# The second model's norms and feed-forward network run inside the third model's projection loop

### What does this kernel compute?

```python
# end of the second model, per node
h = _ln(conv + x, g1, b1)
ffn = jax.nn.gelu(h @ Wf1 + bf1, approximate=False) @ Wf2 + bf2      # 128 -> 512 -> 128
x = _layernorm(x + _ln(ffn + h, g2, b2))
# start of the third model
q = (x @ Wq_w + Wq_b)[dst]
Wk1, Wk2, Wk3 = jnp.split(Wk_w, 3, axis=0)
h_rel = W_r.mean(axis=-1)                                            # W_r: 32 x 128 x 128
k_node = x @ Wk1
proj = jnp.einsum('nd,rdo->nro', x, W_r)                             # 32 products per node
```

### What was edited?

The first four blocks lose their stages. One block remains. Its VectorE and ScalarE norms work on two tiles (three for the first group) instead of 25. The tile loop is written out instead of being a hardware loop; within turn `i` the network runs for tile `i + 3`, the first norm on tiles up to `i + 6`, and the second and third norm on tiles up to `i + 3`. TensorE places the network's products between the eight of the projection. The copy of each tile by GpSimd ahead of the transpose is gone, and ScalarE now copies both transposes out of PSUM. The network's weights are kept in another buffer (`KEPT`), and there is one buffer `hT`, `gT` and one PSUM bank for each of the network's steps instead of five.

```diff
-                norms.norm(dve, H, over(FW, 0, [NT, D]), RWS[:, 0, :], RWS[:, 1, :])
...
-                    with dve.Fori(0, NT // 5) as i:
...
-                    norms.norm(dve, HID, over(FW, 0, [NT, D]), RWS[:, 2, :], RWS[:, 3, :])
-                    s_v.link(dve, dve.tensor_tensor(X[:, :, :], X[:, :, :], HID, ALU.add))
-                    norms.norm(dve, X[:, :, :], over(FW, 0, [NT, D]))
...
+                    def enter(a, b):
+                        norm(H[:, a:b, :], ("in", a), RWS[:, 0, :], RWS[:, 1, :])
...
+                    def leave(a, b):
+                        dve.wait_ge(s_add.sem, b)
+                        hid, x = HID[:, a:b, :], X[:, a:b, :]
+                        norm(hid, ("hid", a), RWS[:, 2, :], RWS[:, 3, :])
+                        v.link(dve, dve.tensor_tensor(x, x, hid, ALU.add))
+                        norm(x, ("out", a))
...
+                    for i in range(NT):            # VectorE
+                        for n in (0, 2, 4):
+                            copy(i, n)
+                        keys(i)
+                        copy(i, 6)
+                        if i + FIRST < NT:
+                            add(i + FIRST)
+                        if i % 2 and i + 2 < NT:
+                            leave(i + 2, i + 4)
+                        if i % 2 == 0 and i + 5 < NT:
+                            enter(i + 5, i + 7)
...
+                    for i in range(NT):            # TensorE
+                        f = i + FIRST
+                        pe.wait_ge(s_v.sem, ready[i])
+                        if f < NT:
+                            turn_h(f)
+                        turn(("x", i), X[:, i, :])
+                        pe.wait_ge(s_xt.sem, turned["x", i])
+                        product(i, 0)
+                        product(i, 1)
+                        if f < NT:
+                            up(f)
+                        product(i, 2)
+                        product(i, 3)
+                        keys(i)
+                        product(i, 4)
+                        product(i, 5)
+                        if f < NT:
+                            down(f)
+                        product(i, 6)
+                        product(i, 7)
...
+                    for i in range(NT):            # ScalarE
+                        if i + FIRST < NT:
+                            column(("h", i + FIRST), hT, ("x", i))
+                        column(("x", i), xT, ("x", i))
+                        copy(i, 1)
+                        copy(i, 3)
+                        if i + FIRST < NT:
+                            gelu(i + FIRST)
+                        copy(i, 5)
+                        act.wait_ge(s_kept.sem, i + 1)
+                        act.dma_start(target[i, :, :, D:2 * D], bc(KEY, 1, TYPES)).then_inc(s_sent.sem, 16)
+                        copy(i, 7)
+                        if i % 2 and i + 2 < NT:
+                            root(("hid", i + 2))
+                            root(("out", i + 2))
+                        if i % 2 == 0 and i + 5 < NT:
+                            root(("in", i + 5))
```

More of the change, by code:

```diff
@@ L1818, in layer1 @@
             aggregate("l1g", HD, True)
[L1821 to L1844, removed]
-                    norms.norm(dve, H, over(FW, 0, [NT, D]), RWS[:, 0, :], RWS[:, 1, :])
-                @block.scalar
-                def _(act):
-                    norms.roots(act)
@@ L1939, in layer2, with bank @@
             M = TYPES + 4
+            RWS = over(KEPT, 0, [4, D])
+            WF1 = over(KEPT, 512, [4 * D])
+            WF2 = over(KEPT, 1024, [4, D])
+            BF1 = over(KEPT, 1536, [4])
+            BF2 = over(KEPT, 1600, [D], F32, 1)
+            H = ACC[:, :, 0:D]
+            FIRST = 3
+            scratch = over(TT, 1024, [FIRST, D])
+            xT, hT = over(TT, 1408, [P]), over(TT, 1536, [P])
+            gT = over(TT, 1664, [4, P])
+            mean, var = over(TT, 2200, [FIRST]), over(TT, 2204, [FIRST])
+            stages = [over(FW, 1024, [4, 512]), over(FW, 1024 + 2048, [4, 512])]
+            KEY = over(FW, 5500, [D])
+            qt = QT[:, 0:NT * LQ].rearrange("p (t q) -> p t q", q=LQ)
+            WRF = WR.rearrange("p r o -> p (r o)")
+            target = d_msg[:, :].rearrange("(t p r) o -> t p r o", p=P, r=TYPES)
             sem = Phase()
-            s_l, s_v, s_pe, s_id = sem("l2w_l"), sem("l2w_v"), sem("l2w_pe"), sem("l2w_id")
+            s_l, s_w, s_id, s_v, s_a = sem("l2w_l"), sem("l2w_w"), sem("l2w_id"), sem("l2w_v"), sem("l2w_a")
             s_r, = sem.rows_moved(1)
+            s_t, s_xt, s_up, s_g, s_dn, s_add = (sem("ffn" + x) for x in ("_t", "_xt", "_up", "_g", "_dn", "_add"))
+            s_prep, s_prepc = sem("l2w_prep"), sem("l2w_prepc")
+            s_pe, s_c, s_key = sem("pr_pe"), [sem(f"pr_c{h}") for h in range(2)], sem("pr_key")
+            s_st, s_kept, s_sent = [sem(f"pr_st{h}") for h in range(2)], sem("pr_kept"), sem("pr_sent")
+            ready, entered, rooted, roots = {}, {}, {}, []
+            turned, moved_in = {}, {}
+            def bank(n):
+                return PS[:, n % 2 + 2 * (n // 2 % 2), :]
             with sem.block() as block:
@@ L1945, in _ @@
                 def _(sp):
+                    for n, w in enumerate(("g1", "b1", "g2", "b2")):
+                        s_l.inc(sp.dma_start(RWS[:, n, :], rows_of("L1_gnn_" + w)), 16)
+                    s_l.inc(sp.dma_start(WF1, A["L1_gnn_Wf1"][:, :]), 16)
+                    s_l.inc(sp.dma_start(WF2, A["L1_gnn_Wf2"].rearrange("(c p) d -> p c d", p=P)), 16)
+                    s_l.inc(sp.dma_start(BF1, A["L1_gnn_bf1"].rearrange("(c p) -> p c", p=P),
+                                         allow_slow_non_contiguous=True), 16)
+                    s_l.inc(sp.dma_start(BF2, row_of("L1_gnn_bf2")), 16)
                     s_id.inc(sp.dma_start(RID.bitcast(I32), A["L2_gnn_rule_ids"].rearrange("(p a) -> p a", a=1)), 16)
@@ L1951, in _ @@
                                    (BQ, A["L2_gnn_Wq_b"].rearrange("(p a) -> p a", a=1))):
-                        s_l.inc(sp.dma_start(t, src), 16)
-                    s_l.wait(sp)
+                        s_w.inc(sp.dma_start(t, src), 16)
+                    for i in range(NT):
+                        for m in range(2):
+                            for h in range(2):
+                                sp.wait_ge(s_c[h].sem, i * 4 + 2 * m + 2)
+                            sp.dma_start(target[i, :, m * 16:(m + 1) * 16, 0:D],
+                                         stages[m].rearrange("p a (r o) -> p (a r) o", o=D)).then_inc(s_st[m].sem, 16)
+                    for s in (s_st[0], s_st[1], s_sent):
+                        sp.wait_ge(s.sem, NT * 16)
                 @block.gpsimd
@@ L1965, in _ @@
                     v = s_v
[L1966 to L1977, removed]
+                    def norm(x, name, gamma=None, beta=None):
+                        n = x.shape[1]
+                        mu, va = mean[:, 0:n], var[:, 0:n]
+                        v.link(dve, dve.tensor_reduce(mu, x, AX.X, ALU.add))
+                        v.link(dve, dve.tensor_scalar(mu, mu, 1.0 / D, None, ALU.mult))
+                        v.link(dve, dve.tensor_tensor(x, x, bc(mu, 2, D), ALU.subtract))
+                        v.link(dve, dve.tensor_tensor(scratch[:, 0:n, :], x, x, ALU.mult))
+                        v.link(dve, dve.tensor_reduce(va, scratch[:, 0:n, :], AX.X, ALU.add))
+                        v.link(dve, dve.tensor_scalar(va, va, 1.0 / D, 1e-5, ALU.mult, ALU.add))
+                        roots.append(name)
+                        rooted[name] = (v.n, va)
+                        dve.wait_ge(s_a.sem, len(roots))
+                        v.link(dve, dve.reciprocal(va, va))
+                        v.link(dve, dve.tensor_tensor(x, x, bc(va, 2, D), ALU.mult))
+                        if gamma is not None:
+                            v.link(dve, dve.tensor_tensor(x, x, bc(gamma, 1, n), ALU.mult))
+                            v.link(dve, dve.tensor_tensor(x, x, bc(beta, 1, n), ALU.add))
@@ new lines, in enter @@
+                    def enter(a, b):
+                        norm(H[:, a:b, :], ("in", a), RWS[:, 0, :], RWS[:, 1, :])
+                        for f in range(a, b):
+                            entered[f] = v.n
+                    def leave(a, b):
[4 more added lines that the diff above has]
+                        norm(x, ("out", a))
+                        for f in range(a, b):
+                            ready[f] = v.n
@@ new lines, in add, with copy @@
+                    def add(f):
+                        dve.wait_ge(s_dn.sem, f + 1)
+                        dve.tensor_tensor(HID[:, f, :], H[:, f, :], PS[:, 7, 0:D], ALU.add).then_inc(s_add.sem, 1)
+                    def copy(i, n):
+                        if i:
+                            dve.wait_ge(s_st[n // 4].sem, i * 16)
+                        dve.wait_ge(s_pe.sem, i * 8 + n + 1)
```

(203 more changed lines are left out.)

### Where does the old version spend its time?

One profiled execution on the slowest core, in us unless ns is written; L12 is line 12 of the kernel. 1 busy time (PEld: TensorE's weight loads), 2 busy tenths in 40 slices (PEclk: granted clock), 3 DMA queues, 4 the chain that ended last, 5 costly groups with the idle time before them and its releaser, 6 DMA issues. The chain is left out here.

```text
span 9843.0 us, 131662 instructions
## 1 busy us (share of the span) xinstructions
PE 5044.3 (51%) x26043; PEld 4146.1 (42%) x26044; DVE 6748.6 (69%) x15119; ACT 2695.7 (27%) x6155; POOL 5024.6 (51%) x5134
## 2 busy tenths in 40 slices
PE   0110145555658888575555555363444465444456
PEld 0110125455535667465224444263444364444445
DVE  9969946666745666775326666777777777777777
ACT  5512225555631222143111111131111142111133
POOL 0037767777766777400017777004777602777710
PEclk9555556666656776688785666695555587555568
DMA  0002222222245676473785555372344374344446
GB/s 13 0 16 50 50 52 51 50 51 50 52 42 171 206 204 204 122 239 97 219 250 154 155 155 156 98 247 70 100 100 100 80 233 135 99 100 101 100 147 208
DMA packets 1095233, 1163.86 MB, mean 118 GB/s; under 512 B 121430, under 2 KB 852351, under 8 KB 1095155
## 3 DMA queue, kind: packets, MB, share of 16 engines
q1 hardware_dynamic: 774467, 670.06, 22.2%
q0 software_dynamic: 187936, 413.32, 18.6%
q10 hardware_dynamic: 132752, 79.71, 2.8%
HBM read 775.30 MB, written 387.30 MB: 118 GB/s over the span
## 5 line engine op out<-in xcount | busy, mean ns | idle before, releaser
L1108 PE MATMUL psum<-sb_qt,sb_fw 128*128 x6688 | 1710.6, 431 | 1798.7 <-DVE sb_xt L994 1777.8
L999 POOL DMA_INDIRECT sb_xt<-scr_tab_xl,sb_xt x1664 | 1674.4, 1006 | 1543.5 <-DVE sb_xt L994 1050.4
L1108 PEld LDWEIGHTS psum<-sb_qt,sb_fw 128*128 128x128 f32 x6688 | 1455.7, 306 | 2032.4 <-issue 2032.3
L1157 ACT ACTIVATE sb_fw<-psum 128x512 f32<-128x512 bf16 x840 | 501.4, 597 | 3764.6 <-PE psum L1102 3759.0
L999 POOL DMA_INDIRECT sb_xt<-scr_tab_dst,sb_xt x880 | 844.4, 960 | 284.6 <-issue 259.9
L999 POOL DMA_INDIRECT sb_xt<-scr_tab_kv,sb_xt x832 | 813.5, 978 | 285.1 <-issue 228.2
L999 POOL DMA_INDIRECT sb_xt<-scr_tab_msg,sb_xt x832 | 800.0, 962 | 299.6 <-issue 226.3
L593 POOL DMA_INDIRECT sb_la<-in_edge_attr,sb_kept x672 | 705.0, 1049 | 285.7 <-issue 219.9
L986 DVE TENSOR_TENSOR sb_fw<-sb_iota,sb_dl 128x512 bf16<-128x512 bf16 x840 | 581.0, 692 | 82.0 <-issue 55.2
L1078 DVE TENSOR_TENSOR sb_fw<-sb_xt,psum 128x512 f32<-128x512 f32 x416 | 285.8, 687 | 466.7 <-DMA sb_xt<-scr_tab_xl,sb_xt 464.7
L485 PE MATMUL psum<-sb_ident,sb_tt 128*128 128x128 f32 x448 | 108.8, 423 | 959.4 <-DVE sb_tt L455 790.0
(11 more groups left out here) (414 smaller groups left out, 11213.3 us busy)
## 6 DMA issues: line engine op xcount, KB each, us to landing
scr_spill<-sb_xt SPq DMA_DIRECT2D x624, 256.0 KB, 2.4
sb_xt<-scr_spill SPq DMA_DIRECT2D x208, 512.0 KB, 4.9
sb_kept<-scr_spill SPq DMA_DIRECT2D x208, 512.0 KB, 5.0
scr_spill<-sb_tt SPq DMA_DIRECT2D x208, 256.0 KB, 2.9
sb_tt<-scr_hot SPq DMA_DIRECT2D x208, 256.0 KB, 5.0
sb_kept<-scr_hot SPq DMA_DIRECT2D x208, 256.0 KB, 5.3
scr_tab_msg<-sb_fw SPq DMA_DIRECT2D x50, 1024.0 KB, 9.2
scr_tab_msg<-sb_fw ACTq DMA_DIRECT2D x25, 2048.0 KB, 14.1
```

The costliest lines, as they stand in the source:

```text
L999: pool.indirect_dma_start(out=ring[:, j, :], out_offset=None, in_=table, in_offset=bass.IndirectOffsetOnAxis(ap=idx[:, j:j + 1], axis=0))\
L1108: m = pe.matmul(qps(b)[:, j, 0:qw], OHT[:, b, j, :], qt[:, bass.ds(tiles[j], 1), :].rearrange("p a q -> p (a q)"), start=True, stop=True)
L1157: act.activation(OHT[:, b, :, :], turned(b), ACT.Copy).then_inc(s_ohc.sem, 1)
```

### How long did it take before?

| | before |
|---|---|
| median of 3 runs | 9835.2 us |
| the profiled execution, its own time | 9844.92 us |
| its span in the trace | 9843.0 us |
| VectorE busy | 6748.6 us (69%) |
| TensorE busy | 5044.3 us (51%) |
| GpSimd busy | 5024.6 us (51%) |
| ScalarE busy | 2695.7 us (27%) |
| transfers issued by SyncE into `d_msg`, 1024 KB | 50, median 9.2 us to landing |
| transfers issued by ScalarE into `d_msg`, 2048 KB | 25, median 14.1 us to landing |

### What did the forecast say?

Writes bounded the old loop; afterwards mostly TensorE's work plus norm waits would. Prologue 49 us plus loop about 430 gives 479 instead of 579; allowing for key transfer, 95 us less: 9740 us, 8 in 10 between 9695 and 9790.

### Did it help?

Run time went down by 0.81%.

| | before | after |
|---|---|---|
| median of the runs | 9836.0 us (4 runs) | 9759.2 us (4 runs, 9755.3 to 9761.2) |
| the profiled execution's span | 9843.0 us | 9757.1 us |
| first weight load to first product of the projection | 4533.5 to 4730.2: 196.7 us | 4526.2 to 4577.6: 51.4 us |
| first product to first edge work (L986) | 4730.2 to 5112.5: 382.3 us | 4577.6 to 5023.7: 446.1 us |
| both | 579.0 us | 497.5 us |

The ratio is 0.9919, with a 95% interval of 0.9907 to 0.9932: 76.8 us faster, where 95 us were forecast. In the two traces the stretch that the change touches is 81.5 us shorter, and it has two parts. What runs ahead of the loop shrank by 145 us. The loop grew by 64 us.

What follows compares the result with a forecast made beforehand.

Steps and rivals of the forecast that it cites:

- the loop before was bound by its writes: Projection loop before the change: DMA engines full (share 1.01) at 283 GB/s, 14.8 us a tile of 4.19 MB.
- What stays ahead of the loop: Prologue before the projection loop: loads 8 us, first norms about 5, W_r sum about 20, two more tiles about 16; 49 us.
- ScalarE's order puts the norms in series with TensorE: In the tile loop, ScalarE takes square roots, which wait for VectorE, before supplying TensorE's next transposed tile.
- TensorE's wait for the tile: Between a turn's last product and the next tile: norms of some 3 us in even turns, some 7 us in odd.
- a norm operation on two tiles: VectorE norms in the tile loop: about 0.35 us per operation, from 3.49 us for 25 tiles.
- TensorE's own work in a turn: Per tile in the loop: products 7.4 us, keys 1.4, network 1.2 each way; with bias and transposes about 12 us.
- the turns at 14 to 15 and 19 us: Tile loop: TensorE's work plus norm waits gives 14 to 15 us and 19 us turns, on average 17, for 22 turns.
- lost overlap of the key transfer: A little allowed for key transfer no longer overlapped, lowering the forecast gain from 100 us to 95 us.
- The way to a slower kernel: Loop gaps halve TensorE's clock: turn 28 us, loop about 710 us, kernel about 10015 us; chance of slower 0.03.

### Why was the prediction right and where it was off?

The main cause of the measured outcome: 145 us of norms, network and loads went from stages in which the DMA engines stood idle (share 0.00 in the network's loop) into a loop that those engines bounded, and 64 us came back because the loop stopped being bound by its writes. What replaced the bound is one point of order on ScalarE. The square roots of a turn's norms stand ahead of the copy of the next turn's transposed tile, so that VectorE's norms and TensorE's products run one after the other. "The stretch" here is the time from the second model's first weight load to the third model's first edge work; a turn of the loop handles one tile, and every other turn is long, since it holds two small norms in place of one. With the two copies moved ahead of the roots and nothing else changed, it took 434.2 us in place of 497.5 (before the change: 579.0), the DMA share returned from 0.84 to 1.00, and the kernel took 9708.4 us, 0.9856 of the kernel before (9849.4 us in that series).

- That the loop before was bound by its writes (14.8 us a tile, DMA share 1.01): right. With the copies reordered it is so again, at 15.0 us a turn.
- What stays ahead of the loop, forecast as 49 us: right, it measured 51 us.
- That ScalarE's order puts the norms in series with TensorE: right, and shown by the reordered kernel. TensorE's wait for the tile was 7.35 us in long turns and 2.65 in short ones, forecast as some 7 and some 3. That these sizes fit is in part luck: a norm operation on two tiles was put at 0.35 us and took 0.42, 0.46 from one start to the next. The Trainium skill says the same of the order, on the page "PSUM — Partial Sum Buffer", section "Engine vs sequencer instructions": ScalarE's and VectorE's queues are strictly first in, first out. The trace agrees: the tile is in PSUM at 4785.2 us, ScalarE stands idle for 4.37 us between the two roots, and copies it only after the second, at 4792.1.
- The term that was mis-sized is TensorE's own work in a turn. It was put at about 12 us, and with the waits the turns at 14 to 15 and 19 us, on average 17. They measured 15.4 and 20.2 us, on average 17.8; less the average wait of 5.0 us that is 12.8 us, small waits included. Over 22 turns the difference is 17 us, nearly all of the 18 us by which the whole stretch came out longer than forecast (497.5 instead of 479). The 5 us that the forecast allowed besides for lost overlap of the key transfer are not seen apart in any run.
- Most of what stretched that term is the clock, which the sum took as constant. With Identity in the place of Gelu, in a turn whose products all ran at the full clock, the same work took 11.1 us (13.76 us from one pair of transposes to the next, at 4764.54 and 4778.30, less a wait of 2.65). Of the 1.7 us between that and 12.8, some 0.4 are a wait for Gelu (next point), and by this estimate 1.3 the clock. After each wait of 7.35 us the first two products took 3.7 us in place of 1.98, 1.7 us more in each long turn; the granted clock of that piece was 0.51, near the lower of the two levels (1.2 GHz). After waits of 2.65 us half the starts took 2.4 to 2.5 us and the other half 1.98, with a granted clock of 1.00 (2.4 GHz) in the one shown below. With six products that nobody reads put into each long wait the stretch was 12.8 us shorter.
- A smaller piece is the wait of the network's second products for Gelu, 0.38 us a turn or about 8 us in all. It comes from the table load of 1.28 us that ScalarE makes before each tile's Gelu. With Identity, which shows no load, the stretch was 17.2 us shorter; the part beyond the wait shows as products at a higher clock (0.90 in the loop in place of 0.88). On the load the Trainium skill, page "ScalarE: Activation LUTs", section "What ACT_TABLE_LOAD costs", gives 1283 ns and a drain besides, 2.66 us together. The trace agrees on the load and shows no drain: the load starts at 4764.88 and the Gelu behind it at 4766.18.
- The way to a slower kernel (the clock at half throughout, a turn of 28 us) did not come about: the granted clock of the loop was 0.88, above the 0.82 of before, and 0.81 with the network left out. It was real in small: it is the cost after the waits.

Neither the 12.8 nor the 17.2 us can be added to the 63 us of the reordering, since a turn can't get shorter than its writes, nor to each other, since both contain clock. Each was measured alone against the kernel after, and in one trace.

The windows that show the clock, in the kernel after: the products behind a long wait, then those behind a short one.

```profile
4792.60:4796.20 3.60, 3.60 (x5) 1.55 (x6) 1.00 (x2) 0.00 (x0) 0.00 (x0) 0.51 0.86 238
...
4773.80:4775.60 1.80, 1.80 (x5) 0.84 (x6) 1.70 (x4) 0.00 (x0) 0.00 (x0) 1.00 0.98 290
```

### What carries over to other kernels?

Work that moves under a bound loop is free only if no engine's program order ties it into the loop's chain. After a fusion look for an engine that executes a short instruction late although its input is there, and for what stands ahead of it in its program: here two copies of 0.43 us together stood for over 6 us behind two square roots, and moving them ahead of the roots gave back 63 of the 64 us that the fusion had cost the loop. The share of the resource that bounded the loop before (here the DMA share, 1.01, then 0.84, then 1.00) tells at a glance whether anything was lost.

### What did the runs show of the hardware?

- Leaving the network out of the loop gave less than expected (31.7 us of some 50): TensorE's gaps became longer, its granted clock in the loop fell from 0.88 to 0.81, and four products took 5.2 to 6.6 us after a gap of over 8 us, where they took 3.70 at the full clock.
- Products that nobody reads keep the clock up only in part: with 5.3 us of them in a gap of 7.5 us, the two products behind it still took from 1.98 to 3.68 us, 3.0 on average.
- A table load does not wait for the input of the activation that it serves: the one ahead of a square root started at 4785.72 us and took 1.28 us, before the variance was there (4787.4), and so cost nothing.
